# Order of the work at the start of the first cross attention: norm, key norms, weight splits and query products

## The diff under test

On VectorE the layer norm's sums and scaling come before and between the key norm's steps. On GpSimd the layer norm's inverse roots come first, then the root for the keys, then the low parts of x0_q1, which move out of the self attention's program; on ScalarE the high parts of x0_q1 come behind the squares of the keys, the two tiles' high parts ahead of the copy of the values, and the copy of the transposed values behind both query copies. On TensorE the query product of a tile starts with the matmuls that need the high parts of the rows alone (`norm.products`, which was there for other stages); for the first tile, the last quarter of the value product and the second tile's transposes are put between those and the matmuls of the low parts. The second tile's product comes ahead of the values' transposes. The norm transposes into banks 5 and 6.

```diff
--- before.py
+++ after.py
@@ -383,7 +383,6 @@
                 w.split_low(pool, "a0_q", u - 1)
             if u in beside:
                 w.split_low(pool, *beside[u])
-        w.split_low(pool, "x0_q1", 3)
 
     def query_high(act, c):
         act.wait_ge(m.q_ready, c + 1)
@@ -473,7 +472,6 @@
                 c, qt = (u - 7) // UN, (u - 7) % UN // 4
                 act.wait_ge(m.o_ready, UN * c + (2, UN)[qt])
                 nc.scalar.activation(oh[:, c, qt * P:(qt + 1) * P], OB[qt][:, 0:P], ACT.Copy).then_inc(m.o_hi, 1)
-        w.split_high(act, "x0_q1", 3)
 
     def maxima(dve, u):
         n = shape_of(units[u][1])[1]
@@ -807,18 +805,21 @@
             last.then_inc(m.u_ready, 1)
 
     def tensor(pe):
+        def transpose_next():
+            context(pe, 1, [KT - 1])
+            norm.transpose(pe, 1)
+
+        first = [w.parts("x0_q0", kt) for kt in range(KT)]
         before.finish(pe)
-        context(pe, 1, range(KT))
+        context(pe, 1, range(KT - 1))
         norm.transpose(pe, 0)
-        norm.transpose(pe, 1)
-        norm.wait_split(pe, 0)
-        query(pe, 0, 0)
+        w.wait(pe, "x0_q0")
+        norm.products(pe, 0, QB[0][:], first, transpose_next).then_inc(m.q_ready, 1)
         pe.wait_ge(m.kn_done, 1)
         context_transposes(pe, kn, KTB, m.kt_ready)
+        norm.products(pe, 1, QB[1][:], first).then_inc(m.q_ready, 1)
         pe.wait_ge(m.v_out, 1)
         context_transposes(pe, vn, VTB, m.vt_ready)
-        norm.wait_split(pe, 1)
-        query(pe, 0, 1)
         for u in range(X0_GROUPS):
 
             pe.wait_ge(m.q_out, NT * (u + 1))
@@ -889,10 +890,11 @@
     def scalar(act):
         act.wait_ge(m.k_ready, 1)
         nc.scalar.activation(ksq[:], KB[:], ACT.Square).then_inc(m.k_sq, 1)
+        w.split_high(act, "x0_q1", 3)
+        norm.high(act, 0)
+        norm.high(act, 1)
         act.wait_ge(m.v_ready, 1)
         nc.scalar.activation(vn[:], VB[:], ACT.Copy).then_inc(m.v_out, 1)
-        for t in range(NT):
-            norm.high(act, t)
         act.wait_ge(m.w_done, 1)
         act.wait_ge(m.kt_ready, 1)
         nc.scalar.activation(kT[:].rearrange("p j i n -> p (j i n)"), KTB[:], ACT.Copy, scale=wqk[:]).then_inc(
@@ -900,9 +902,8 @@
         for t in range(NT):
             query_out(act, 0, t)
             query_square(act, 0, t)
-            if t == 0:
-                act.wait_ge(m.vt_ready, 1)
-                nc.scalar.activation(vT[:].rearrange("p j i n -> p (j i n)"), VTB[:], ACT.Copy).then_inc(m.vt_out, 1)
+        act.wait_ge(m.vt_ready, 1)
+        nc.scalar.activation(vT[:].rearrange("p j i n -> p (j i n)"), VTB[:], ACT.Copy).then_inc(m.vt_out, 1)
         for u in range(X0_GROUPS):
             names = ahead(u)
             for i in range(PAIRS):
@@ -943,13 +944,20 @@
 
         nc.vector.tensor_scalar(wqk[:], k.norms[:, 0:1], k.norms[:, 1:2], HD ** -0.5, ALU.mult,
                                 ALU.mult).then_inc(m.w_done, 1)
+        before.output(dve, 0)
+        norm.moments(dve, 0)
         dve.wait_ge(m.k_sq, 1)
         nc.vector.tensor_reduce(kss[:], grouped(ksq[:]), AX.X, ALU.add).then_inc(m.kss_part, 1)
+        norm.normalise(dve, 0)
+        before.output(dve, 1)
+        norm.moments(dve, 1)
         dve.wait_ge(m.kss_part, 1)
         nc.vector.tensor_scalar(kss[:], kss[:], 1.0 / HD, EPS, ALU.mult, ALU.add).then_inc(m.kss_done, 1)
-        boundary(dve, before, norm)
+        norm.low(dve, 0)
+        norm.normalise(dve, 1)
         dve.wait_ge(m.krs_done, 1)
         nc.vector.tensor_tensor(grouped(kn[:]), grouped(KB[:]), wide(krs[:], HD), ALU.mult).then_inc(m.kn_done, 1)
+        norm.low(dve, 1)
         for t in range(NT):
             query_sums(dve, 0, t)
         mask = k.mask[:].unsqueeze(2).to_broadcast([P, NT, PER, CTX])
@@ -993,10 +1001,11 @@
         nc.gpsimd.tensor_tensor(rq[:, u % 2], qv[:], k.half[:].to_broadcast([P, NS]), ALU.pow).then_inc(m.rq_done, 1)
 
     def gpsimd(pool):
+        norm.inverse_roots(pool)
         pool.wait_ge(m.kss_done, 1)
         nc.gpsimd.tensor_tensor(krs[:], kss[:], k.half[:].to_broadcast([P, QUARTER]), ALU.pow).then_inc(
             m.krs_done, 1)
-        norm.inverse_roots(pool)
+        w.split_low(pool, "x0_q1", 3)
         query_root(pool, 0)
         for u in range(X0_GROUPS):
             names = ahead(u)
@@ -1880,7 +1889,7 @@
         with ExitStack() as late:
             with ExitStack() as early:
                 first_sems = counted(early)
-                n1 = Norm(ctx, k, "n1", k.acc, NT, k.ps[0:2])
+                n1 = Norm(ctx, k, "n1", k.acc, NT, k.ps[5:7])
                 second_sems = counted(late)
                 n2 = Norm(ctx, k, "n2", k.acc, NT, k.ps[5:7])
                 n3 = Norm(ctx, k, "n3", k.acc, NT, (k.ps[5], k.ps[1]))
```

## The program it belongs to

```python
x = _layernorm(x + _L0_attn_ref(x, ...), axis=-1)          # x: (4, 256, 512)
x = _layernorm(x + _L0_xattn_ref(x, ctx_4096, ...), axis=-1)

# in _L0_xattn_ref: 32 query heads, 8 key heads, head size 128
q = (hidden_states @ Wq.T).reshape(bsz, q_len, H, HD).transpose(0, 2, 1, 3)
k = (cross_attention_states @ Wk.T).reshape(bsz, kv_len, KVH, HD).transpose(0, 2, 1, 3)
v = (cross_attention_states @ Wv.T).reshape(bsz, kv_len, KVH, HD).transpose(0, 2, 1, 3)
q, k = _rmsnorm(q, q_norm_w), _rmsnorm(k, k_norm_w)
scores = jnp.einsum('bqhd,bhkd->bhqk', q, k) * scale       # k, v repeated per group
```

## Where the time went without the edit

| | us |
|---|---|
| median of 3 executions | 539.81 |
| lowest, highest | 538.27, 541.63 |
| the profiled execution's own time | 540.63 |
| span of its slowest core (core 3) | 538.8 |
| spans of its 8 cores | 534.3 to 538.8 |
| PE (TensorE matmul) busy | 474.8 (88%) |
| POOL (GpSimd) busy | 315.8 (59%) |
| ACT (ScalarE) busy | 290.0 (54%) |
| DVE (VectorE) busy | 278.4 (52%) |

### Profiler output for the unedited kernel

One profiled execution on the slowest core, in us unless ns is written; L12 is line 12 of the kernel. 1 busy time (PEld: TensorE's weight loads), 2 busy tenths in 40 slices (PEclk: granted clock), 3 DMA queues, 4 the chain that ended last, 5 costly groups with the idle time before them and its releaser, 6 DMA issues.

```text
span 538.8 us, 8486 instructions; the slowest of 8 cores (534.3 to 538.8 us)
## 1 busy us (share of the span) xinstructions
PE 474.8 (88%) x2982; PEld 395.9 (73%) x2982; DVE 278.4 (52%) x609; ACT 290.0 (54%) x793; POOL 315.8 (59%) x281
## 2 busy tenths in 40 slices
PE   2779996999999996749998999999878999999964
PEld 2657663767777764538997989998666999999843
DVE  1278726265555554672456655556545354444524
ACT  2588723465555561323585677775812476566630
POOL 1088945355555584632196968778831095765961
PEclk9599997999999987958998999999999999999976
DMA  7994114744444446000029234242440246441000
GB/s 196 334 223 141 33 69 126 265 158 161 154 156 154 162 150 234 0 0 1 2 74 317 92 145 149 86 158 85 150 156 1 76 160 235 157 165 71 2 0 19
DMA packets 12825, 67.60 MB, mean 125 GB/s; under 512 B 2672, under 2 KB 3184, under 8 KB 5232
## 3 DMA queue, kind: packets, MB, share of 16 engines
q1 hardware_dynamic: 12784, 67.06, 37.2%
HBM read 66.80 MB, written 0.26 MB: 124 GB/s over the span
## 4 chain that ended last, share of the span: by engine, by line
PE 69%; DVE 11%; ACT 7%; POOL 6%; issue 4%; DMA 2%; SPq 1%; POOLq 0%; ACTq 0%; DVEq 0%
PE bank L54 44%; PE bank L1739 5%; POOL w_low L164 4%; PE bank L805 2%; PE bank L797 2%; ACT w_high L150 2%; PE bank L1761 2%; DMA w_raw<-in_a_wq 2%; DVE a_ol L1417 1%; PE bank L239 1%; PE bank L833 1%; PE bank L625 1%; PE bank L258 1%; PE bank L264 1%; PE bank L610 1%
## 5 line engine op out<-in xcount | busy, mean ns | idle before, releaser
L164 POOL TENSOR_TENSOR w_low<-w_raw,w_high 128x512 fp32r<-128x512 f32 x159 | 203.5, 1302 | 51.4 <-ACT w_high L150 51.4
L150 ACT ACTIVATE w_high<-w_raw 128x512 fp32r<-128x512 f32 x152 | 87.1, 632 | 5.8 <-DMA w_raw<-in_a_wq 5.8
L54 PE MATMUL bank<-xT_high,w_high 128*128 128x256 f32 (+1 forms) x176 | 51.5, 293 | 4.9 <-DVE w_low L167 4.8
L1289 POOL TENSOR_TENSOR a_pb<-a_pb,a_rinv 128x512 f32<-128x512 f32 (+1 forms) x32 | 25.8, 828 | 43.9 <-DVE a_rinv L1404 43.8
L54 PE MATMUL bank<-xT_low,w_high 128*128 128x256 f32 (+1 forms) x176 | 50.8, 289 | 0.0
L54 PE MATMUL bank<-xT_high,w_low 128*128 128x256 f32 (+1 forms) x176 | 50.7, 288 | 0.0
L1593 POOL TENSOR_TENSOR x_pb<-x_pb,x_rinv 128x640 f32<-128x640 f32 x16 | 20.0, 1253 | 37.5 <-DVE x_rinv L1702 37.5
L1342 ACT ACTIVATE a_pb<-bank,a_nmax 128x256 f32<-128x256 f32 x64 | 26.4, 418 | 25.8 <-DVE a_nmax L1396 24.6
L54 PEld LDWEIGHTS bank<-xT_high,w_high 128*128 128x128 f32 x176 | 34.2, 194 | 6.0 <-DVE w_low L167 5.1
L54 PE MATMUL bank<-w_high,a_oh 128*128 128x512 f32 x72 | 30.5, 424 | 6.7 <-DVE a_ol L1418 5.9
L54 PEld LDWEIGHTS bank<-xT_low,w_high 128*128 128x128 f32 x176 | 34.3, 195 | 0.1
(11 more groups left out here) (280 smaller groups left out, 1359.3 us busy)
## 6 DMA issues: line engine op xcount, KB each, us to landing
w_raw<-in_x_wq SPq DMA_DIRECT2D x16, 1024.0 KB, 5.9
w_raw<-in_x_wo SPq DMA_DIRECT2D x16, 1024.0 KB, 5.5
w_raw<-in_a_wo SPq DMA_DIRECT2D x9, 1024.0 KB, 5.9
w_raw<-in_a_wq SPq DMA_DIRECT2D x8, 1024.0 KB, 6.1
w_raw<-in_x_wk SPq DMA_DIRECT2D x3, 1024.0 KB, 18.6
w_raw<-in_x_wv SPq DMA_DIRECT2D x3, 1024.0 KB, 5.2
w_raw<-in_f_w SPq DMA_DIRECT2D x2, 1024.0 KB, 5.3
w_raw<-in_a_wk SPq DMA_DIRECT2D x1, 1024.0 KB, 5.2
```

The costliest lines, as they stand in the source:

```text
L54: last = nc.tensor.matmul(out, lhsT, rhs, start=start and i == 0, stop=stop and i == len(passes) - 1, skip_group_check=cover)
L150: self.nc.scalar.activation(self.high[:, slot, c], raw, ACT.Copy).then_inc(self.m.high_act, 1)
L164: self.nc.gpsimd.tensor_tensor(self.low[:, slot, c], raw, f32(self.high[:, slot, c]), ALU.subtract).then_inc(self.m.low_pool, 1)
L1289: last = nc.gpsimd.tensor_tensor(pv, pv, rinv[:, p % 2, :, q:q + 1].to_broadcast([P, 2, S - q * P]), ALU.mult)
```

## A guess before measuring

TensorE was taken to bound the kernel from group 0 on, so delay ahead is paid in full. Idle time of 5.3 - 1.4 = 3.9 us plus up to 2.3 us of clock gave 5.6 us expected: 534.2 us, range 531.5 to 537.5.

## Measured

New time over old: 0.9891, so faster.

| | before | after |
|---|---|---|
| median | 539.81 us | 533.93 us (533.72 to 534.56, 4 executions) |
| the profiled execution's own time | 540.63 us | 533.95 us |
| span of its slowest core | 538.8 us (core 3) | 532.2 us (core 1) |
| spans of its 8 cores | 534.3 to 538.8 us | 526.3 to 532.2 us |
| PE busy / POOL busy | 474.8 / 315.8 us | 470.2 / 316.4 us |

The ratio of after to before is 0.9891, with a 95% interval of 0.9852 to 0.9931: 5.9 us of 539.8, and by the interval between 3.7 and 8.0.

What follows compares the result with a forecast made beforehand.

Steps and rivals of the forecast that it cites:

- its own sum for a clock that holds: Between self attention and cross attention: 3.9 us of idle time plus 2.3 us of slow work, 6.2 us; 5.6 us was expected.
- GpSimd's 5.95 us of low parts and key root ahead of the norm's root leave the path: Before group 0: 4.97 us of low parts and 0.98 us of key root no longer precede the root, ready about 83 us.
- TensorE's waits filled by the rest of the value product and the second transposes: Before group 0: the value product's last quarter and second transposes fill TensorE's wait for the first tile's low parts; no separate size.
- The clock: Before group 0: if the shorter gap keeps the clock up, 4.6 us of slow work shrink by 2.3 us; expected in most executions.
- The idle time left, 1.4 us: Before group 0: two evacuation waits of 0.6 us with hand-over stay, for the first tile's high parts and last query product.
- the core whose rows carried the sum: The profile rows before, 82 to 101 us: TensorE busy 13.7 of 19.0 us, idle 5.3, which the forecast started from.
- The later load of x0_q2, the query weights of group 2, costs TensorE nothing: In the groups: x0_q1's low parts end 6.4 us later; x0_q2 lands near 99 us, ScalarE waits briefly, TensorE loses nothing.
- The large loss that was feared: At group 2: its query product waits for x0_q2's low parts longer than the 6 us gained, about 542 us; slower 0.04.
- the chances: Whole kernel: faster by over 1% 0.52, within 1% 0.44, slower 0.04.

## Afterwards

### Why the prediction was right

The time forecast was 534.2 us, the time measured 533.93, and by the ratio 5.9 us were gained. The main cause is that TensorE no longer runs dry between self attention and cross attention. In the stretch from the last attention matmul to the first query transpose its idle time fell from 6.46 to 1.80 us, and because it no longer idled, its clock stayed at 2.4 GHz and the same matmuls took 12.80 instead of 15.08 us: 6.95 us, of which 6.35 reached the end of the span. That the forecast came within 0.3 us of the time is in part luck: it took the idle time saved 0.8 us too small and what is lost behind the stretch (0.6 us) at nothing, and these two errors have opposite signs; and it was set 0.6 us below its own sum for a clock that holds.

- **GpSimd's 5.95 us of low parts and key root ahead of the norm's root leave the path: right, but it was not the only thing that held the root.** The root was forecast for 83 us and came at 82.81. With the splits of x0_q1 moved alone, high parts and low parts, the stretch was 18.2 instead of 21.55 us, and the kernel 3.9 us faster (ratio 0.9928). Before, however, VectorE's sums for that root ended at 86.92 us, and GpSimd took the root only 0.42 us later (0.42 to 0.44 on all cores). The sums were late too: VectorE waited 2.15 us for the squares of the keys, which ScalarE made behind the four high parts of x0_q1, and a small operation of the key norm took 1.05 us beside a low part, where it took 0.16 to 0.17 once the splits had moved (kernel before, core 3):

```profile
83.42 0.69 DVE L947 TENSOR_REDUCE x_kss<-x_ksq 128x4 f32<-128x512 f32 x1 [2.15 <-ACT x_ksq L891]
84.14 1.05 DVE L949 TENSOR_SCALAR x_kss<-x_kss 128x4 f32<-128x4 f32 x1
86.77 0.15 DVE L214 TENSOR_SCALAR n_ve<-n_mv 128x1 f32<-128x1 f32 x1
87.34 0.55 POOL L232 TENSOR_TENSOR n_rs<-n_ve,minus_half 128x1 f32<-128x1 f32 x1
```

  With the splits moved alone the sums ended 3.7 us into the stretch instead of 6.7, and the root began at 3.8 instead of 7.1. By these rows about 2 of the 3.3 us come from ScalarE's high parts, which the forecast did not name; that is an estimate, as no kernel moved one kind of split alone.
- **TensorE's waits filled by the rest of the value product and the second transposes: right, and larger than thought.** With TensorE's order alone put back, the stretch was 18.25 instead of 14.6 us. At full clock the two parts simply add up: the splits moved alone give 16.7 us on the cores that kept the clock; with the splits put back, 19.85 us less the 2.66 that its matmuls lost to the clock is 17.2; the kernel before with its idle time filled took 19.1. So the splits save 2.4 to 2.6 us, TensorE's order 1.9 to 2.1, both together 4.5.
- **The clock: right, 2.3 us forecast for a clock that holds and 2.28 measured.** Its weight in the cause was shown by itself: with 17 unused matmuls in the idle time before, the clock stayed at 1.00 and the stretch fell by 2.45 us. It doesn't split between the parts: either part alone left a gap of 2.6 to 2.7 us in TensorE's work, and the clock fell on most cores, costing 1.5 us in the median with the splits moved alone and 2.7 with them put back. With both it stayed at 1.00 on all eight cores. The Trainium skill, "TensorE: Matmul & The Clock Gate", section "What's actually happening", says that the engine is throttled by default and that activity releases it, by a window that runs free of the kernel. The traces agree: with the splits moved alone, each core of one execution had the same idle time within 0.05 us, and the granted clock of the stretch was 1.00 on two cores, 0.91 on five and 0.82 on one.
- **The idle time left, 1.4 us: mis-sized.** Behind the projection it was 1.03 us: 0.78 for the first tile's high parts, as thought, but only 0.25 for the last query product (core 1 after), since the values' transposes (0.60 us) now lie in that wait:

```profile
94.60 1.09 PE L834 MATMUL bank<-ident,x_q 128*128 128x128 f32 x8 [0.25 <-ACT x_q L857]
```

  And the core whose rows carried the sum idled 6.03 us before, the median core 6.46. These two make the 0.8 us between the 3.9 forecast and the 4.66 measured.
- **The later load of x0_q2, the query weights of group 2, costs TensorE nothing: this step failed.** The landing was right for the slowest core (99 us forecast, 98.86 in its chain of waits). The load went out 12.3 us into the stretch on every core, 6.1 later than before, but took 4.8 to 4.9 us on four cores and 6.6 to 7.1 on the other four; why isn't shown. ScalarE waited 0.6 to 0.7 us on the former, which lost nothing, and 2.4 to 2.9 us on the latter. Behind that wait come its copy of the next query product, VectorE's work on the scores (the subtraction of their maxima slowed from 0.69 to between 0.95 and 1.38 us beside a low part on GpSimd), and VectorE's low parts of the product of values and output weights (x_ul), which TensorE needs before it overwrites their banks. So group 1 began up to 0.8 us late on those four (core 1; the wait before was 0.69 us):

```profile
103.80 1.38 DVE L980 TENSOR_TENSOR x_pb<-x_pb,x_mx 128x512 f32<-128x512 f32 x1
106.52 1.07 PE L834 MATMUL bank<-ident,x_q 128*128 128x128 f32 x8 [1.44 <-DVE x_ul L877]
```

  With two of the four low parts of x0_q1 made on VectorE the load went out 1.4 us earlier, and the loss was gone on all cores (92.9 us from the first to the last query transpose, against 93.6 or 93.7 on those four). The large loss that was feared, the query product of group 2 waiting for its low parts (about 542 us), did not come: the trace shows no wait of TensorE for them on any core.
- **Parts that add nothing by themselves.** Once the splits were out of the way, the kernel with the old order of VectorE took 18.2 us for the stretch and the one with the layer norm ahead of the key norms 18.25, both with TensorE's old order. TensorE is at the context's value product until then in either case. With TensorE's new order it was not tried. There TensorE comes to the first transposes 4.6 us into the stretch, and the scaled rows were ready at 4.0 us with VectorE's new order and at 4.9 with the old, so it may be worth 0.3 us: an estimate from these rows.

The gain is close to the 1% line (ratio 0.9891, interval 0.9852 to 0.9931), as the chances had it.

### What to carry to other kernels

Look at a seam between stages for idle time of the engine that bounds what comes next, and price it twice: the gap, and what its clock costs in the work behind it. Here the second part came back on every core only when both changes had shortened the gaps. Work that nobody needs yet, such as a weight split for the next group, belongs behind the short operations that others wait for. When the queue ahead of an operation looks like its cause, look also at when its input was ready: here the input came only 0.42 us before the operation began, and was itself late by work of ScalarE. And ask what it releases: here it held a raw buffer, the next load went out 6 us later, and a part of the gain went back there.

### What the runs showed of the hardware

- TensorE's clock fell to 1.2 GHz on every core of the kernel before: on two cores in the first gap, of 2.7 us (the four transposes behind it took 1.05 and 1.11 us), on the other six in the second, of 2.3 us, behind transposes that still took 0.66 us. With one gap of 2.7 us (splits moved alone) it fell on all eight cores of one execution and on six of eight of another, with the same instructions. A median of several cores or executions is needed to price such a gap.
- Filling idle time with useless matmuls made the kernel faster (ratio 0.9972).
- Some operations of VectorE are held up by GpSimd. The scaling of 128x512 rows took 0.55 us alone and 1.37 to 1.40 us when it met a low part on GpSimd, while the sum over the 128x512 squares of the keys took its 0.69 us beside one. The Trainium skill, "SBUF — State Buffer", section "SBUF: two separate sides", describes the port pair that the two share as a lock held for a whole instruction, and the traces agree: the slowed scaling began at 81.76 us, the low part it met ended at 82.85, and the scaling at 83.13. It happens in the kernel before as well, where a 128x4 operation of the key norm took 1.05 us beside a low part and 0.16 us after the change.
